# The last graph's normalisation shared out anew, and the last residual and the identity kept in other tensors, in a three-layer graph network

### Which function is being tuned?

```python
# x: 16 x 512 x 256, adj: 16 x 512 x 512 (dense storage), W: 256 x 256, all float32
def layer(x, adj, W, b):
    return einsum('bnm,bmh->bnh', adj, einsum('bnf,fh->bnh', x, W)) + b
h = relu(layer(x, adj, W1, b1))
h = relu(layer(h, adj, W2, b2))
z = x + layer(h, adj, W3, b3)
out = (z - mean(z)) / sqrt(var(z) + 1e-5)     # along the 256 features
```

### What was edited?

The identity's float32r copy is allocated ahead of the weights instead of among the small tensors at the end. The last residual's high and low part go to the first 256 columns of the first-layer tensors `h1T_hi` and `h1T_lo` (free by then) instead of `x_hi` and `x_lo`, and so wait for the second layer's support of the last graph. In the last graph ScalarE centres and scales tiles 0 and 1 and issues one store for both; VectorE does tiles 2 and 3, which SyncE stores one by one. GpSimd negates the means of tiles 0 and 1, each behind its tile's root, and no longer that of tile 2.

```diff
--- before.py
+++ after.py
@@ -77,6 +77,7 @@
 
 
         ident = sb("ident", [P, P])
+        ident_r = sb("ident_r", [P, P], F32R)
         w_raw = sb("w_raw", [P, 3, FT, F])
         w_hi = sb("w_hi", [P, 3, FT, F], F32R)
         w_lo = sb("w_lo", [P, 3, FT, F], F32R)
@@ -110,7 +111,6 @@
         mean_var = sb("mean_var", [P, MT, 2])
         var_eps = sb("var_eps", [P, MT])
         rstd = sb("rstd", [P, MT])
-        ident_r = sb("ident_r", [P, P], F32R)
         minus_mean = sb("minus_mean", [P, MT])
         last_var = sb("last_var", [P, MT])
         last_rstd = sb("last_rstd", [P, MT])
@@ -122,6 +122,8 @@
         acc_c = [bank(f"acc_c{k}") for k in range(2)]
         first_turned = turned + acc_b
 
+
+        last_x_hi, last_x_lo = h1T_hi[:, 0, :F], h1T_lo[:, 0, :F]
 
         HALF_PARTS = [(i, range(i * PER_BANK, (i + 1) * PER_BANK), acc_c[i]) for i in range(HALVES)]
         LAST_PARTS = [(i, range(i, i + 1), acc) for i, acc in enumerate([acc_c[0], turned[0], turned[1], acc_c[1]])]
@@ -260,9 +262,9 @@
                 sp.dma_start(out_dram[B - 1, :, mine], y[(B - 1) % SLOTS][:, mine]
                              ).then_inc(stored[(B - 1) % SLOTS], DMA)
 
+            sp.wait_ge(y_normed, 2 * (B - 2) + 1)
+            store_last(range(2, 3))
             sp.wait_ge(y_normed, 2 * (B - 2) + 2)
-            store_last(range(2))
-            sp.wait_ge(y_normed, 2 * (B - 2) + 3)
             store_last(range(3, 4))
             sp.wait_ge(stored[(B - 2) % SLOTS], 2 * dma_count(0, B - 2))
             sp.wait_ge(stored[(B - 1) % SLOTS], 2 * dma_count(0, B - 1 - SLOTS) + 3 * DMA)
@@ -325,18 +327,18 @@
             bias_x(0, B - 1)
             n, last_x = MT - 1, x_rows[(B - 1) % SLOTS]
             pool.wait_ge(x_biased, B)
-            pool.wait_ge(ax_done, FT * B)
-            nc.gpsimd.tensor_copy(x_hi[:, n], last_x[:, n]).then_inc(last_x_hi_ready, 1)
+            pool.wait_ge(s2_done, HALVES * B)
+            nc.gpsimd.tensor_copy(last_x_hi, last_x[:, n]).then_inc(last_x_hi_ready, 1)
             pool.wait_ge(last_x_hi_ready, 1)
-            nc.gpsimd.tensor_tensor(x_lo[:, n], last_x[:, n], x_hi[:, n].bitcast(F32), ALU.subtract
+            nc.gpsimd.tensor_tensor(last_x_lo, last_x[:, n], last_x_hi.bitcast(F32), ALU.subtract
                                     ).then_inc(last_x_lo_ready, 1)
             root(0, B - 2, HALF_PARTS)
-            root(0, B - 1, LAST_PARTS[:-1], last_var, last_rstd)
-            for _, tiles, _ in LAST_PARTS[2:-1]:
-                mine = slice(tiles.start, tiles.stop)
+            for part in LAST_PARTS[:2]:
+                root(0, B - 1, [part], last_var, last_rstd)
+                mine = slice(part[1].start, part[1].stop)
                 nc.gpsimd.tensor_scalar(minus_mean[:, mine], mean_var[:, mine, 0], -1.0, None, ALU.mult
                                         ).then_inc(minus_ready, 1)
-            root(0, B - 1, LAST_PARTS[-1:], last_var, last_rstd)
+            root(0, B - 1, LAST_PARTS[2:], last_var, last_rstd)
 
         @block.tensor
         def _(pe):
@@ -477,9 +479,8 @@
                 s = (B - 1) % SLOTS
                 pe.wait_ge(ident_r_ready, 1)
                 pe.wait_ge(last_x_lo_ready, 1)
-                for part in (x_hi, x_lo):
-                    nc.tensor.matmul(LAST_PARTS[-1][2][:, :F], ident_r[:], part[:, MT - 1],
-                                     start=part is x_hi, stop=False)
+                for first, part in ((True, last_x_hi), (False, last_x_lo)):
+                    nc.tensor.matmul(LAST_PARTS[-1][2][:, :F], ident_r[:], part, start=first, stop=False)
                 for ks, tiles in ((range(PER_BANK), range(2)), (range(PER_BANK, MT), range(2)),
                                   (range(MT), range(2, 3)), (range(MT), range(3, 4))):
 
@@ -630,13 +631,12 @@
                 for n in tiles:
                     last = centre_and_scale(B - 2, n, mean, rstd, n + 1)
                 last.then_inc(y_scaled, 1)
-            for i, tiles, _ in LAST_PARTS[2:-1]:
-                act.wait_ge(minus_ready, 1)
-                centre_and_scale(B - 1, tiles[0], minus_mean, last_rstd, MT + 1).then_inc(y_scaled, 1)
-                mine = slice(tiles.start, tiles.stop)
-                act.wait_ge(y_scaled, 3)
-                act.dma_start(out_dram[B - 1, :, mine], y[(B - 1) % SLOTS][:, mine]
-                              ).then_inc(stored[(B - 1) % SLOTS], DMA)
+            for i, tiles, _ in LAST_PARTS[:2]:
+                act.wait_ge(minus_ready, i + 1)
+                last = centre_and_scale(B - 1, tiles[0], minus_mean, last_rstd, MT + i + 1)
+            last.then_inc(y_scaled, 1)
+            act.wait_ge(y_scaled, HALVES + 1)
+            act.dma_start(out_dram[B - 1, :, :2], y[(B - 1) % SLOTS][:, :2]).then_inc(stored[(B - 1) % SLOTS], DMA)
 
         @block.vector
         def _(dve):
@@ -814,7 +814,7 @@
             s3(B - 1)
             dve.wait_ge(x_biased, B)
             add_last(LAST_PARTS)
-            scale(0, B - 1, LAST_PARTS[:2], mean_var[:, :, 0], last_rstd)
+            scale(0, B - 1, LAST_PARTS[2:3], mean_var[:, :, 0], last_rstd)
             i, _, acc = LAST_PARTS[-1]
             n = MT - 1
             dve.wait_ge(mean_ready, 2 * (B - 1) + i + 1)
```

### Where does the old version spend its time?

One profiled execution on the slowest core, in us unless ns is written; L12 is line 12 of the kernel. 1 busy time (PEld: TensorE's weight loads), 2 busy tenths in 40 slices (PEclk: granted clock), 3 DMA queues, 4 the chain that ended last, 5 costly groups with the idle time before them and its releaser, 6 DMA issues.

```text
span 409.2 us, 6891 instructions
## 1 busy us (share of the span) xinstructions
PE 402.8 (98%) x2538; PEld 358.5 (88%) x2538; DVE 311.0 (76%) x646; ACT 181.3 (44%) x301; POOL 105.7 (26%) x81
## 2 busy tenths in 40 slices
PE   8999999999999999999999999999999999999995
PEld 5889889898898989989898898989989898898994
DVE  3665978869687795978869787795978869787545
ACT  3646263461726426163461725427163361724334
POOL 3422303323122232303323122232302323126012
PEclk9999999999999999999999999999999999999999
DMA  8993071361805418053360805418062260201003
GB/s 255 205 178 56 26 151 30 104 102 38 168 2 135 72 51 155 26 131 50 97 110 29 177 2 130 76 51 155 26 136 46 91 116 26 77 2 52 2 2 104
DMA packets 137352, 35.24 MB, mean 86 GB/s; under 512 B 117104, under 2 KB 136816, under 8 KB 137328
## 3 DMA queue, kind: packets, MB, share of 16 engines
q1 hardware_dynamic: 137040, 34.61, 38.8%
q10 hardware_dynamic: 288, 0.26, 0.2%
HBM read 26.48 MB, written 8.39 MB: 85 GB/s over the span
## 4 chain that ended last, share of the span: by engine, by line
PE 97%; DVE 1%; DMA 1%; issue 0%; POOL 0%; POOLq 0%; ACT 0%; DVEq 0%
PE acc_b L345 11%; PE acc_b L349 11%; PE acc_b L346 11%; PE acc_c L345 10%; PE acc_c L346 10%; PE acc_c L349 10%; PE acc_a L345 6%; PE acc_a L381 5%; PE acc_a L382 5%; PE acc_a L385 5%; PE acc_a L346 5%; PE acc_a L349 5%; DMA adj_raw<-in_adj 1%; PE turned L371 0%; DVE stats L736 0%; DVE y L732 0%
## 5 line engine op out<-in xcount | busy, mean ns | idle before, releaser
L276 POOL TENSOR_TENSOR x_lo<-x_rows,x_hi 128x1024 fp32r<-128x1024 f32 x15 | 36.2, 2411 | 149.4 <-DVE x_hi L692 149.4
L345 PE MATMUL acc_c<-s_hi,adjT_hi 128*128 128x256 f32 x248 | 68.6, 277 | 0.0
L346 PE MATMUL acc_c<-s_lo,adjT_hi 128*128 128x256 f32 x248 | 68.5, 276 | 0.0
L349 PE MATMUL acc_c<-s_hi,adjT_lo 128*128 128x256 f32 x248 | 68.5, 276 | 0.0
L552 ACT ACTIVATE axT_hi<-acc_a 128x512 fp32r<-128x512 f32 x32 | 19.1, 598 | 105.8 <-PE acc_a L349 104.5
L545 ACT ACTIVATE adjT_hi<-turned 128x512 fp32r<-128x512 f32 x62 | 36.7, 600 | 52.9 <-DVE turned L648 49.7
L291 POOL TENSOR_TENSOR rstd<-var_eps,minus_half 128x2 f32<-128x2 f32 x30 | 22.5, 750 | 133.5 <-DVE var_eps L720 133.5
L750 DVE TENSOR_SCALAR y<-y,mean,rstd 128x256 f32<-128x256 f32 x56 | 50.5, 943 | 4.7 <-POOL rstd L291 4.7
L346 PE MATMUL acc_b<-adjT_lo,s_hi 128*128 128x512 f32 x128 | 49.8, 389 | 0.0
L345 PE MATMUL acc_b<-adjT_hi,s_hi 128*128 128x512 f32 x128 | 49.8, 389 | 0.0
L349 PE MATMUL acc_b<-adjT_hi,s_lo 128*128 128x512 f32 x128 | 49.8, 389 | 0.0
(11 more groups left out here) (99 smaller groups left out, 977.4 us busy)
## 6 DMA issues: line engine op xcount, KB each, us to landing
adj_raw<-in_adj SPq DMA_DIRECT2D x60, 256.0 KB, 4.5
out_y<-y SPq DMA_DIRECT2D x31, 256.0 KB, 2.2
x_rows<-in_x SPq DMA_DIRECT2D x15, 512.0 KB, 3.5
adj_raw<-in_adj SPq DMA_DIRECT2D x1, 1024.0 KB, 8.0
w_raw<-in_W SPq DMA_DIRECT2D x3, 256.0 KB, 8.3
b_rows<-in_b SPq DMA_DIRECT2D x1, 512.0 KB, 10.2
x_rows<-in_x SPq DMA_DIRECT2D x3, 128.0 KB, 4.3
x_rows<-in_x ACTq DMA_DIRECT2D x1, 128.0 KB, 2.8
```

The source lines that it names most:

```text
L276: nc.gpsimd.tensor_tensor(x_lo[:], x_rows[s][:], x_hi[:].bitcast(F32), ALU.subtract).then_inc(x_lo_ready, 1)
L345: nc.tensor.matmul(acc, st_hi, mv_hi, start=start, stop=False)
L346: mm = nc.tensor.matmul(acc, st_hi, mv_lo, start=False, stop=False)
L349: return nc.tensor.matmul(acc, st_lo, mv_hi, start=False, stop=stop)
```

### How fast was the old version?

| | |
|---|---|
| median time | 411.3 us |
| the profiled execution's own time | 411.03 us |
| its span | 409.2 us |
| TensorE matmul (PE) busy | 402.8 us (98%) |
| VectorE (DVE) busy | 311.0 us (76%) |
| ScalarE (ACT) busy | 181.3 us (44%) |
| GpSimd (POOL) busy | 105.7 us (26%) |
| chain that ended last | PE 97%, DVE 1%, DMA 1% |
| granted TensorE clock | 0.999 |

### Faster or slower?

The kernel needs nearly the same time, 0.16% less.

The changed kernel takes 410.49 us (median of 15 runs, 410.19 to 410.79), the kernel before 411.28 us beside it (15 runs, 410.89 to 411.49). The ratio is 0.9984, 95% interval 0.9977 to 0.9992: a gain of 0.16%, or 0.33 to 0.95 us.

The account below looks back on a forecast made before the run. TensorE was taken to bound the steady state, its work unchanged, so the effect was sought in the tail and tensor places. Stores 0.3 plus last root 0.05 gave 0.35 us off 411.3: 411.0 us, range 410.5 to 411.4.

Parts of the forecast that it names:

- the stated gain of 0.35 us: Whole kernel, from its tail: 0.3 us for the stores plus 0.05 us for the last root, off 411.3 us.
- The main mechanism: Tail stores: tiles 0, 1 and 2 leave sooner, so the last 128 KB should find free queues.
- the two terms of the sum: Tail: 0.3 us from the last store's earlier landing and 0.05 us from a shorter last root.
- The term of the stores: End of kernel: tiles 0 and 1 leave about 0.7 us sooner, tile 2 too; the last landing gains 0.3 us.
- The term of the last root: Tail, GpSimd: the root's 0.68 us may lose 0.05 with VectorE scaling one tile beside it instead of two.
- the removed negation: Tail, GpSimd: dropping tile 2's negated mean (0.23 us) ahead of the last root frees at most some hundredths.
- VectorE's scaling ahead of the last one: Tail: one tile scaled instead of two wins nothing, as VectorE already idled from 405.80 to 406.02 awaiting the root.
- The places of the identity and the residual: Identity's move shifts large tensors 512 bytes a partition, no row ties pace to it; residual copy's move: nothing.
- a slower TensorE (415.1 us): One dense stage: 384 matmuls each 0.01 us slower if pace depends on place, 415.1 us; chance of slower 0.08.

### Why was the prediction right, and where its sum was short?

- **The cause.** The change makes the last store wait less for the stores ahead of it. Before, the 512 KB of the last graph's output left within 0.8 us of each other (405.8 to 406.6) and filled the DMA queues at about 350 GB/s until 408.27; the changed kernel issues the pair of tiles 0 and 1 at 405.3 and tile 2 at 405.8, and tile 3's data, issued at 406.6 in both, is done at 407.87. The last store lands 1.7 us behind its issue instead of 2.1, and from VectorE's last operation to the end it is 2.21 us instead of 2.64. Holding the pair's store back by one wait, with all engines' work unchanged, brought it to 2.49 us and the time to 410.93; leaving the pair's store out of the kernel before brought 2.64 to 2.42. A second, smaller part is a shorter reciprocal root ahead of the last scaling, 0.14 us, whose cause stays open.
- **No change clear of 0.2%.** The forecast put 0.81 on a time within 0.2% of before; the ratio is 0.9984 (0.9977 to 0.9992), so 0.16% faster, and the interval reaches past 0.2%. The time fell at the very edge of the range, and the stated gain of 0.35 us is less than half of the measured 0.79. The main mechanism was the stated one, but the two terms of the sum were too small, and the reason given for the smaller one was wrong.
- **The term of the stores** was 0.3 us, taken from 128 KB at 350 GB/s (0.37) less a margin; the traces show 0.43. The pair was said to leave about 0.7 us sooner and left 0.5 us sooner, which was still enough. What counts is when the burst ends, and the pair and tile 2 both moved. With one of VectorE's scalings left out of the kernel before, the pair alone left 0.36 us sooner, and 2.64 us became 2.38: 0.26 us. The 0.17 us from there to 2.21 I put down to tile 2's store, which left 0.26 us ahead of tile 3's before and 0.83 us after; no run moved it alone. Counting 0.9 us from issue to first data and then the bytes in flight at 350 GB/s gives the end of the data within 0.06 us in five kernels, 408.24 before and 407.89 after among them.
- **The term of the last root** (the reciprocal root on GpSimd that tile 3's scaling waits for) was 0.05 us; the traces show 0.14 (1.57 less 1.43 us from the last variance to VectorE's end). This step failed in its reason too. It gave the gain to VectorE scaling one tile beside the root instead of two; with one of the two scalings left out of the kernel before, the root still took 0.68 us. That the removed negation frees next to nothing was right: put back into the changed kernel, it cost 0.03 us. What makes the root 0.68 us long in the kernel before and 0.55 in the changed one is not settled. Two differences are left. ScalarE centres tile 2 beside the root before, from 405.25, and not after; but in the changed kernel ScalarE scaled beside the roots of tiles 1 and 2, and these took 0.57 and 0.58 us. And VectorE's first scaling starts 0.15 to 0.16 us ahead of the root in all four kernels with the old sharing, and 0.06 us ahead of it in all four with the new one. No run changed either alone, nor the negation together with ScalarE's work.
- **VectorE's scaling ahead of the last one** was said to win nothing, since VectorE idled until the root came. That was right: with one scaling left out of the kernel before, VectorE idled 0.53 us instead of 0.21, and tile 3's scaling started 1.02 us behind the last variance's operation instead of 1.03.
- **The places of the identity and the residual** were said to change nothing, with a slower TensorE (415.1 us) as the way to slower. With the new places alone the kernel took 411.25 us against 411.16, ratio 1.0007 (0.9997 to 1.0017). That was right; the copies of the residual, which now stand behind the second layer's support, were done at 385.8, 12 us ahead of their use at 398.05 and not 15.
- **The sum.** The two terms that the traces show give 0.43 + 0.14 = 0.57 us, inside the measured gain of 0.33 to 0.95 us. Some 0.2 us of the 0.79 us between the medians stay unexplained. The two traces can't tell whether the body has a part in it: the changed kernel's ran 0.17 us behind that of before, but its profiled execution took 0.15 us more than its median and that of before 0.25 us less. Such offsets come from execution to execution: two kernels whose bodies hold the same work (the one before and the one without the pair's store) started the same addition, late in the body, at 363.56 and 363.18. That is also why spans of single executions, 0.4 us apart here, say less than the tail measured from an operation near the end.
- The Trainium skill, DMA: Bandwidth & Descriptors, section "Issuing engines are not separate DMA queues", says that transfers begun by different engines run on the same 16 DMA engines and interleave. The traces agree: with the pair's store held back on ScalarE's queue, the data of SyncE's last store ended 1.58 us behind its issue (406.84 to 408.42) instead of 1.25 (406.62 to 407.87).

### What carries over to other kernels?

When a kernel ends with a store, measure its last stores as one burst: add up their bytes, divide by the rate that the trace shows, and see whether the last store's data starts on its own or behind the others'. Give the early tiles to the engine that is idle, so that their stores are through before the last one is issued; here that was worth 0.4 us behind the last operation, whatever the engines gained ahead of it. Leave a store ahead of the last at least its own transfer time.

### What did the runs show of the hardware?

- From the issue of the burst's first store to its first data it took 0.86 to 0.97 us (405.84 to about 406.75 before). From the end of the last data to the end of the span it took 0.88 to 0.97 us in four kernels whose bursts ended between 407.63 and 408.42. Only the first half of that belongs to the store: tile 3's store landed 2.1 us behind its issue before and 1.7 us after, at about 408.7 and 408.3, so some 0.4 us behind its last data, and the kernel ended about 0.5 us later. By these numbers I estimate that a lone 128 KB store costs about 2.2 us behind the last operation, only 0.37 of which is transfer.
- The same page of the Trainium skill, DMA: Bandwidth & Descriptors, in its section "Anatomy of one DMA — SWDGE (gpsimd) path", puts a fixed cost of about 2.0 us on a transfer that GpSimd issues, most of it waiting for the write's receipt. SyncE and ScalarE issue the stores here, and the measured cost is another: of 1.7 us to landing, 1.3 are not transfer, and about 0.9 of these lie ahead of the first data.
- One GpSimd operation on 128 numbers, the same in both kernels, took 0.54 to 0.58 us in most places and 0.68 in one, in four traces of kernels with the old sharing. Neither the second scaling beside it nor, by itself, the negation ahead of it was the cause.
